# Sequence and expert layers: gate weights and the third unit table moved into the expert units

### What does this kernel compute?

```python
x = x + attn(layernorm(x))         # 2 x 1024 tokens of 128: a linear recurrence over 64 complex states
x = x + ffn(layernorm(x))

def ffn(x):                        # C=128, I=512, E=8, K=2
    logits = relu(xf @ Wr1 + br1) @ Wr2 + br2
    gates = softmax(logits)
    tg, ti = top_k(gates, K)
    tg = softmax(tg / K)
    out = silu(xf @ Ws1 + bs1) @ Ws2 + bs2            # shared expert, every token
    for e in range(E):
        h = silu(xf @ We1[e] + be1[e]) @ We2[e] + be2[e]
        out = out + sum(tg * (ti == e))[:, None] * h  # each token has two of eight experts
    return out
```

### What was edited?

On ScalarE the Tanh over all gates comes after the sixteenth shared activation and no longer after the tenth, and the second Tanh comes in unit 12. On VectorE the bias sum over the expert weights and the first two weight copies stand between the third `choose` and the third `put`; the gate subtraction stands behind the fourth `choose`. The third unit table is made in seven steps in units 1 to 7 (before, three steps ahead of the units and four in units 1 to 4), and the weights of the choices in units 8, 9, 10 and 14.

```diff
+CHOICE_AT = 8
...
-            for n in range(5, 10):
+            for n in range(5, IC * GROUPS):
                 shared_silu(n)
             act.wait_ge(shifted, 1)
             act.activation(rising[:], gates[:], ACT.Tanh, scale=0.5).then_inc(halved, 1)
-            for n in range(10, 12):
-                shared_silu(n)
-            act.wait_ge(wdiff, 1)
-            act.activation(wtmp[:, 1, :], wtmp[:, 0, :], ACT.Tanh, scale=0.25).then_inc(tanhed, 1)
-            for n in range(12, IC * GROUPS):
-                shared_silu(n)
+
+            def choice_tanh():
+                act.wait_ge(wdiff, 1)
+                act.activation(wtmp[:, 1, :], wtmp[:, 0, :], ACT.Tanh, scale=0.25).then_inc(tanhed, 1)
...
+                if u == CHOICE_AT + 4:
+                    choice_tanh()
...
-            choose(2)
-            put(2)
-            tally(1)
-            choose(3)
-            put(3)
-            tally(2)
-            table(1)
...
-            def weights_of_choice():
+            def inverse_of_falling():
 
                 v.wait_ge(halved, 1)
                 link(v.tensor_scalar(gates[:], rising[:], -1.0, 1.0, ALU.mult, ALU.add))
                 link(v.reciprocal(gates[:], gates[:]))
+
+            def gates_of_halves():
+
                 link(v.scalar_tensor_tensor(gates[:], rising[:], 1.0, gates[:], ALU.add, ALU.mult))
                 link(v.tensor_reduce(gsum[:], gates[:], AX.X, ALU.add))
+
+            def choice_difference():
+
                 link(v.reciprocal(ginv[:], gsum[:]))
                 link(v.tensor_tensor(wtmp[:, 0, :], gates[:, :, 1], gates[:, :, 0], ALU.subtract))
                 v.tensor_tensor(wtmp[:, 0, :], wtmp[:, 0, :], ginv[:], ALU.mult).then_inc(wdiff, 1)
+
+            def weights_of_choice():
+
+                v.wait_ge(tanhed, 1)
+                v.tensor_scalar(wk[:, 0, :], wtmp[:, 1, :], -0.5, 0.5, ALU.mult, ALU.add)
+                v.tensor_scalar(wk[:, 1, :], wtmp[:, 1, :], 0.5, 0.5, ALU.mult, ALU.add).then_inc(wk_made, 1)
...
-            weights_of_gates()
+            choose(2)
             v.wait_ge(ld_ex, 32)
             ex = exw_s[:].rearrange("p (e w) -> p e w", e=E)
             link(v.tensor_tensor(ex[:, :, OB2:], ex[:, :, OB2:], bs2_s[:, None, :].broadcast_to([P, E, C]), ALU.add))
             set_weights(offs[0], 0)
             set_weights(offs[1], 1)
-            weights_of_choice()
+            put(2)
+            tally(1)
+            choose(3)
+            weights_of_gates()
+            put(3)
+            tally(2)
+            table(1)
             add_shared(0)
             offsets(next_regs, SEG_AT[1], SEGMENTS[1][1])
-            list_classes(2)
-            list_rows(2)
-            mark_past(2)
             add_shared(1)
-            v.wait_ge(tanhed, 1)
-            v.tensor_scalar(wk[:, 0, :], wtmp[:, 1, :], -0.5, 0.5, ALU.mult, ALU.add)
-            v.tensor_scalar(wk[:, 1, :], wtmp[:, 1, :], 0.5, 0.5, ALU.mult, ALU.add).then_inc(wk_made, 1)
             add_shared(2)
...
                 if u == 1:
+                    list_classes(2)
+                elif u == 2:
+                    list_rows(2)
+                elif u == 3:
+                    mark_past(2)
+                elif u == 4:
                     step_experts(2)
-                elif u == 2:
+                elif u == 5:
                     sum_experts(2)
-                elif u == 3:
+                elif u == 6:
                     step_rows(2)
-                elif u == 4:
+                elif u == 7:
                     sum_rows(2)
+                elif u == CHOICE_AT:
+                    inverse_of_falling()
+                elif u == CHOICE_AT + 1:
+                    gates_of_halves()
+                elif u == CHOICE_AT + 2:
+                    choice_difference()
+                elif u == CHOICE_AT + 6:
+                    weights_of_choice()
```

### What does the profiler show before the change?

How to read it: one execution, slowest core, us unless ns; L and a number is a source line. 1 busy time by engine, 2 the same in 40 slices (tenths; PEclk the granted TensorE clock), 3 DMA queues, 4 the chain that set the end, 5 groups by cost and what they waited for, 6 DMA issues and landing times.

```text
span 162.9 us, 3553 instructions
## 1 busy us (share of the span) xinstructions
PE 144.3 (89%) x1082; PEld 120.5 (74%) x1082; DVE 117.4 (72%) x400; ACT 99.3 (61%) x326; POOL 113.3 (70%) x132
## 2 busy tenths in 40 slices
PE   6955989899799995499999999999999999999950
PEld 2323758668267763286988999999999999999850
DVE  1999999989775188986598666656666666798333
ACT  3488977462864310334766777776777777988401
POOL 5598999642877777777777677777576767685600
PEclk9999999999999999569999999999999999999997
DMA  3879960400011111721322225242211194055324
GB/s 114 238 221 402 417 268 4 116 0 0 16 53 49 58 58 49 164 70 49 98 66 85 67 84 148 71 128 69 80 50 48 32 331 126 34 166 167 110 83 129
DMA packets 19717, 18.40 MB, mean 113 GB/s; under 512 B 2818, under 2 KB 17410, under 8 KB 19698
## 3 DMA queue, kind: packets, MB, share of 16 engines
q1 hardware_dynamic: 17426, 13.48, 26.9%
q0 software_dynamic: 2272, 4.69, 8.3%
HBM read 11.43 MB, written 6.73 MB: 111 GB/s over the span
## 4 chain that ended last, share of the span: by engine, by line
PE 66%; DVE 15%; ACT 5%; DMA 5%; POOL 4%; issue 3%; SPq 0%; ACTq 0%; POOLq 0%; DVEq 0%
PE bank L1200 19%; PE bank L1211 19%; PE bank L1065 6%; PE bank L1082 6%; PE bank L1000 4%; PE bank L1021 3%; PE bank L1185 3%; DVE wring L904 2%; DMA tt<-y_rows 2%; DMA xs<-in_x 2%; PE bank L1012 2%; PE bank L981 2%; DMA y_rows<-zs,dest_u 1%; DVE bn L594 1%; ACT xr L499 1%
## 5 line engine op out<-in xcount | busy, mean ns | idle before, releaser
L432 POOL DMA_INDIRECT y_rows<-zs,dest_u x39 | 51.2, 1314 | 19.9 <-DVE zs L917 18.7
L555 ACT ACTIVATE he<-bank,wring 128x128 f32<-128x128 f32 x156 | 44.6, 371 | 6.9 <-PE bank L1200 6.9
L1200 PE MATMUL bank<-xgt,wring 128*128 128x128 f32 x312 | 41.7, 277 | 0.2
L1211 PE MATMUL bank<-wring,he 128*128 128x128 f32 x312 | 41.3, 275 | 0.4 <-DVE zs L917 0.4
L426 POOL DMA_INDIRECT sorted_rows<-xr,pos_u x32 | 32.1, 1004 | 9.5 <-issue 9.5
L1200 PEld LDWEIGHTS bank<-xgt,wring 128*128 128x128 f32 x312 | 37.9, 192 | 1.1 <-DVE wring L904 0.9
L1211 PEld LDWEIGHTS bank<-wring,he 128*128 128x128 f32 x312 | 38.0, 192 | 0.6 <-DVE zs L917 0.6
L904 DVE COPY wring<-exw_s 128x1156 f32 x39 | 29.9, 768 | 6.4 <-DVE zs L917 2.5
L917 DVE TENSOR_TENSOR zs<-bank,wring 128x128 f32<-128x128 f32 x39 | 11.3, 291 | 17.1 <-PE bank L1211 17.1
L1065 PE MATMUL bank<-xn2t,shw_s 128*128 128x512 f32 x32 | 18.2, 657 | 4.3 <-ACT hs L469 4.3
L1082 PEld LDWEIGHTS bank<-shw_s,hs 128*128 128x128 f32 x128 | 17.0, 201 | 5.3 <-issue 4.8
(11 more groups left out here) (186 smaller groups left out, 194.2 us busy)
## 6 DMA issues: line engine op xcount, KB each, us to landing
exw_s<-in_exw SPq DMA_DIRECT2D x1, 4112.0 KB, 16.3
xg<-sorted_rows SPq DMA_DIRECT2D x39, 65.0 KB, 2.3
tt<-y_rows SPq DMA_DIRECT2D x3, 512.0 KB, 4.4
xs<-in_x SPq DMA_DIRECT2D x4, 256.0 KB, 3.9
out_x<-xs SPq DMA_DIRECT2D x3, 256.0 KB, 2.3
y_rows<-zs,dest_u POOLq DMA_INDIRECT x39, 2.2
sorted_rows<-pad_rows SPq DMA_DIRECT2D x8, 65.0 KB
shw_s<-in_shw SPq DMA_DIRECT2D x1, 514.0 KB, 5.0
```

What stands on the lines that cost most here:

```text
L432: pool.indirect_dma_start(y_dram, bass.IndirectOffsetOnAxis(dest_u[:, u:u + 1], 0), ys[:, b, :], None).then_inc(scattered[b], 16)
L555: act.activation(he[:, b, c, :], HU[b][c // 2][:, c % 2 * P:c % 2 * P + P], ACT.Silu, bias=wring[:, b, OB1 + c:OB1 + c + 1]).then_inc(h_ma ...
L1200: ins = pe.matmul(HU[b][c // 2][:, c % 2 * P:c % 2 * P + P], wring[:, b, c * P:c * P + P], xgt[:, b, :], start=True, stop=True)
L1211: ins = pe.matmul(YB[:, 0:C], he[:, b, c, :], wring[:, b, OW2 + c * C:OW2 + c * C + C], start=(c == 0), stop=(c == IC - 1))
```

### What were the times without the change?

| what | value |
|---|---|
| time, median of three | 164.66 us |
| the profiled execution's own time, and its span | 164.66 us, 162.9 us |
| busy share of PE, DVE, ACT, POOL | 89%, 72%, 61%, 70% |
| chain that ended last: PE, DVE, ACT, DMA | 66%, 15%, 5%, 5% |
| granted TensorE clock, 65.2 to 69.2 and 69.2 to 73.3 us, in tenths | 5 and 6, elsewhere 9 |
| spreads (L426), 32 | 1004 ns each, one every 1.26 us; the last starts at 83.04 us |
| scatters (L432), 39 | 1314 ns each; the first starts at 84.31 us, the last at 154.21 us |
| weight copies (L904), 39 | 768 ns each |
| third table finished (L812) | 88.15 us |

### What was predicted before the run?

TensorE's order of shared products set the pace up to 63 us, then it stood still 4.29 us for ScalarE. An earlier start of 6.7 us less 0.9 us in the loop gives 5.8 us: 164.66 becomes 158.9 us, range 157.5 to 161.0.

### What happened to the run time?

New time over old: 0.9657, so faster.

The changed kernel takes 159.12 us (median of four, 158.51 to 159.96), beside 164.87 us (164.26 to 165.31) for the kernel before in the same set: a ratio of 0.9657, with a 95% interval of 0.9601 to 0.9714. That is 5.75 us less. All ratios here come from fast runs alone and are not the plain quotients of the medians beside them.

The account below looks back on a forecast made before the run.

Parts of the forecast that it names:

- the 8.29 us wait for the gate subtraction: ScalarE, amid the shared activations: idle 8.29 us for the subtraction at the end of VectorE's queue, so TensorE stands still 4.29 us.
- The start: First unit's row transposition: eight shared products left from 62.97 us take 7.0 us, so about 70.0 us, 6.7 us earlier.
- the slow groups after the stall: TensorE behind its standstill: clock falls, two pairs take 2.07 and 1.91 us, not 1.02 and 1.05; third also long.
- The payback in the loop: Unit loop: table steps make units about 2.1 us, not 1.9, in six or seven units; 0.9 us taken off.
- The other inputs: Before the units: bias sum and two copies (2.7 us) fit VectorE's idle 3.18 us; tables done at 66.2 us.
- the scatters still begin at 84.3 us: GpSimd, behind the spreads: the scatters' start stays at 84.3 us despite the earlier units.
- eight result buffers cover the lead: Unit loop: eight result buffers absorb the units' lead over scatters that begin at 84.3 us.
- The rival: Scatters, stuck behind spreads until 84 us, become the limit and starve result buffers and late loads: about 166 us; slower 0.02.
- The two terms: Whole kernel: 6.7 us gained by the earlier first transposition, 0.9 us paid back in the unit loop; net 5.8 us.

### Why was the prediction right?

**The cause.** The kernel before made ScalarE wait twice, in the middle of the shared expert's activations, for VectorE's gate work (8.29 us at the first Tanh, 3.73 us at the second), although its result is first needed at unit 30. TensorE needed those activations, stood still for 4.29 us and then ran two groups of products at half clock, 2.07 and 1.91 us where 1.02 and 1.05 us are usual, and a third partly so, 1.51 us. These lines of the kernel before show the second wait and the third group:

```profile
71.68 0.22 ACT L546 ACTIVATE wtmp<-wtmp 128x16 f32<-128x16 f32 x1 [3.73 <-DVE wtmp L885]
70.99 1.51 PE L1065 MATMUL bank<-xn2t,shw_s 128*128 128x512 f32 x2
```

The change takes that round trip between the two engines out of the path: the first unit begins 7.05 us earlier. With all else as in the change but the gate weights ahead of the units, the kernel took 162.93 us (ratio 0.9843 to the kernel before), against 0.9657 with the whole change. With the gate weights left in the units, and the bias sum, the first weight copies and the first three steps of the third table back ahead of them (the other four steps in units 4 to 7), it took 159.85 us (0.9666), all of the gain.

**Neither half is enough.** With only both Tanh moved behind the shared activations, the time was 165.98 us (ratio 1.0029): the waits moved from between the activations to the first units. With only the subtraction moved ahead, it was 167.28 us (1.0127): ScalarE then waited 8.36 us for the second round. With the change but its first Tanh back in its old place, it was 159.46 us (0.9613): ScalarE has a hole of 2 us there. So what had to leave was the second round, the chain from Tanh to choice weights, and the first only had to come early or late. The prediction named only the 8.29 us wait for the gate subtraction, the first of the two; removing that one alone gained nothing, so it named one of the two waits that cost the time. Its forecast did not suffer, since the change takes both away.

**The start.** The prediction said that the eight remaining groups of shared products, at their full-clock spacing, take 7.0 us, so that the first unit's transposition moves from 76.73 to about 70.0 us, 6.7 us. It moved to 69.68 us. The rest, 0.3 us, came from before the stall: VectorE began the fourth choice at 57.56 us and not at 57.85 us.

**The clock.** The prediction counted the slow groups after the stall as regained. Of the 6.7 us, 4.4 us is the standstill (with what comes before its first product), and 2.3 us is what the three groups behind it took beyond their usual spacing: 4.91 us from start to start, and 2.61 us at 0.86, 0.89 and 0.86 us. Before, the clock's tenths were 5 and 6 from 65.2 to 73.3 us, and the granted clock was 0.50 of full speed from 67.4 to 71.0 us; after, every slice but the last shows 9. So TensorE ran at the lower of its two levels, 1.2 GHz, behind the stall, and at 2.4 GHz elsewhere. The Trainium skill, page "TensorE: Matmul & The Clock Gate", section "Part 1: The HAM clock gate", says that "the default state is throttled, and activity releases the throttle". The trace agrees: the shared first product's two instructions took 2.07 us right behind the stall and 1.02 us once TensorE had been busy again.

**The payback in the loop.** The prediction took off 0.9 us for table steps and gate weights in six or seven more crowded units. From the first to the thirteenth unit's bias the kernel before took 23.82 us and the changed one 24.91 us: 1.09 us. The four later table steps cost the same as before, in units three later (2.03 to 2.30 us from bias to bias, where 1.9 us is usual). New are two units of 2.28 and 2.10 us with the table's first steps, and one of 2.34 us with the reciprocal. From there to the last unit it made up 0.36 us: 0.23 us of that is one unit of the kernel before whose transposition waited for its rows, and the rest stays open. The net loss from first to last unit is 7.06 - 6.33 = 0.7 us.

**The other inputs.** The prediction expected that bias sum and copies (2.7 us) fit in VectorE's 3.18 us before the third placing. They did, with 0.27 us left. But with them put back behind the second table, the time was 159.81 us (ratio 0.9649 beside 0.9657), since VectorE also stands idle for 2.67 us before the third shared sum. The prediction had counted the move among what makes the early start possible; it is not needed for that.

**One step that missed.** The prediction said that the scatters still begin at 84.3 us. They began at 86.39 us. Units and spreads now overlap for longer, and a weight copy beside a spread holds it: the 32 spreads took 34.3 us of GpSimd and not 32.1. The forecast that eight result buffers cover the lead held: VectorE waited for no scatter in the loop, and GpSimd had caught up by the 23rd. The rival, in which the scatters become the limit, did not come about.

**The sum.** 6.7 - 0.9 = 5.8 us was forecast, 158.9 us; the medians differ by 5.75 us, 159.12 us. The two terms were off by 0.3 us and 0.2 us, both toward a smaller gain than the traces show: these give 7.06 - 0.73 = 6.33 us at the last bias, and 6.15 us between the profiled executions. The four times of the changed kernel spread over 1.45 us, so the agreement to 0.05 us is in part luck.

### What carries over to other kernels?

Look in each in-order engine for work whose result is needed late but which waits in front of work that is needed now, and follow the whole round trip: removing only its first wait (167.28 us) or only its place on one engine (165.98 us) moved the stall on, and gained nothing. Then ask of each further piece how much idle time its old place has; 2.7 us of copies were free in either place, because 2.67 us stood idle there. When an engine's gap grows, price the clock too, by what the trace shows behind such a gap.

### What was not expected of the hardware?

**A gap without a fall of the clock.** With the gate weights ahead of the units TensorE stood still for 3.19 us, and the products behind it took 1.12 and 1.06 us at a granted clock of 1.00. In the kernel before, a gap of 4.29 us was followed by 2.07 us. With both Tanh behind alone, gaps of 3.08 and 2.16 us, with 1.3 us of products between them, were followed by 2.07, 1.91 and 1.90 us, at a granted clock of 0.50 from 77 to 81 us. The runs' mean clocks say the same: 0.980 to 0.991 in the four with the gate weights ahead of the units, 0.949 to 0.977 in the ten with both Tanh behind alone. So a gap of some 3 us cost only its own length in one kernel, and in another, where a second gap followed, three slow groups as well.

**Spreads held by weight copies.** These are lines of the changed kernel's timelines, of POOL and then of DVE:

```profile
75.62 0.96 POOL L427 DMA_INDIRECT sorted_rows<-xr,pos_u  x1 [0.30 <-issue]
...
78.15 1.70 POOL L427 DMA_INDIRECT sorted_rows<-xr,pos_u  x1 [0.30 <-issue]
80.16 1.80 POOL L427 DMA_INDIRECT sorted_rows<-xr,pos_u  x1 [0.30 <-issue]
82.26 0.96 POOL L427 DMA_INDIRECT sorted_rows<-xr,pos_u  x1 [0.30 <-issue]
...
86.39 0.96 POOL L433 DMA_INDIRECT y_rows<-zs,dest_u  x1 [0.30 <-DVE zs L923]
```

```profile
78.97 0.76 DVE L910 COPY wring<-exw_s 128x1156 f32 x1
...
81.08 0.76 DVE L910 COPY wring<-exw_s 128x1156 f32 x1
...
83.10 0.76 DVE L910 COPY wring<-exw_s 128x1156 f32 x1
```

A spread takes 0.96 us when no copy is beside it, as at 75.62 us. The spreads at 78.15 and 80.16 us, beside which a copy began 0.8 and 0.9 us after their start, ended at 79.85 and 81.96 us, each 0.12 us after the end of its copy (79.73 and 81.84 us). The spreads at 74.03 and 85.00 us ended 0.12 and 0.13 us after their copies. The one at 82.26 us, beside which a copy began only 0.12 us before its end, was not held and took 0.96 us. The Trainium skill, page "SBUF — State Buffer", section "Who interferes with whom", says that VectorE's copies can take a pair of ports that GpSimd shares, as an exclusive lock, so that descriptors for GpSimd's transfers have to wait. The trace agrees so far as four spreads end 0.12 to 0.13 us behind a copy. No run here took the copies away, so it is read from times alone. Here it cost nothing, since GpSimd was off the path.
